# The scans' first loads issued between the stores of dt, in other tiles, with the square root first

### What does this kernel compute?

```python
x = x + conv_branch(groupnorm(x))                      # 32 groups of 3 channels
# in conv_branch:
xz = x @ in_proj_w.T                                   # 96 -> 2 * 192
xc, z = jnp.split(xz, 2, axis=-1)
xc = silu(depthwise_conv_3x3(xc) + conv_b)             # 192 channels, L = 4096 tokens
x0 = xc.reshape(b, d, L)                               # by rows
x1 = xc.transpose(0, 1, 3, 2).reshape(b, d, L)         # by columns
xs = stack([x0, x1, x0[..., ::-1], x1[..., ::-1]], 1)  # 4 directions
dts, Bs, Cs = split(einsum('bkdl,kcd->bkcl', xs, x_proj_w), [r, r + n], axis=2)   # r = 6, n = 16
dts = softplus(einsum('bkrl,kdr->bkdl', dts, dt_projs_w) + dt_projs_b)
As = -exp(A_logs)
# scan over l, state hs of 192 x 16 per direction:
dA = exp(dt[..., None] * As)
hs = hs * dA + (dt * xt)[..., None] * Bt[:, :, None, :]
y  = einsum('bkdn,bkn->bkd', hs, Ct)                   # then + xs * Ds
# the directions are summed, layer norm, * silu(z), @ out_proj_w.T
...
```

### Which lines change?

In stage 1, SyncE now issues all stores of dt, and between them the loads of the scans' first three tiles: x2 and ccol after the stores of xs, the four pairs of reps, and dt2. The tiles that they fill (dt2, x2, u, ccol, state, d_diag) now lie in the tensor early, which in stage 1 holds the input and the padded image and later x1 and tiles of the last stages; the slices of dt move to arena and reps. The waits at the end of stage 1 for its stores are gone; each scan, load or write that needs a store waits for it itself. In stage 1 the square root comes first on ScalarE, Aneg and d_diag are made at the start of phase2, and the first convolution is issued after four of the early projections. Tiles of later stages are placed in early too, which leaves their operations as they are (not shown).

```diff
+DT_RING = 3
+REP_RING = 6
+UP = 3
+EARLY = L + CT * PAD * PAD
...
+        "early": sb("early", [128, EARLY]),
         "x_loaded": sem("x_for_z_loaded"),
-        "late_stored": [sem(f"dt_late_stored_{n}") for n in range(6)],
+        "dt_stored": [sem(f"dt_stored_{n}") for n in range(8)],
+        "xs_stored": [sem(f"xs_stored_{c}") for c in range(NSEG)],
+        "rows_stored": [sem(f"rows_stored_{c}") for c in range(NSEG)],
+        "cols_stored": sem("xs_cols_stored"),
+        "rows_cols_stored": sem("rows_cols_stored"),
+        "dt_loaded": [sem(f"dt_loaded_{n}") for n in range(DT_RING)],
+        "x_loaded_at": [sem(f"x_loaded_{n}") for n in range(DT_RING)],
+        "rep_loaded": [sem(f"rep_loaded_{n}") for n in range(REP_RING)],
+        "ccol_loaded": [sem("ccol_loaded_even"), sem("ccol_loaded_odd")],
...
+def scan_inputs(keep):
+    early = keep["early"]
+    taken = [0]
+    def part(count):
+        taken[0] += count
+        return early[:, taken[0] - count:taken[0]]
+    return {
+        "dt2": part(DT_RING * SEG).rearrange("p (r t) -> p r t", r=DT_RING),
+        "x2": part(DT_RING * SEG).rearrange("p (r t) -> p r t", r=DT_RING),
+        "u": part(UP * 2 * SEG).rearrange("p (r m t) -> p r m t", r=UP, m=2),
+        "ccol": part(2 * NG * NI * NTB).rearrange("p (s g n b) -> p s g n b", s=2, g=NG, n=NI),
+        "state": part(DB * NG * NP),
+        "d_diag": part(DB * DW)[0:DW, :].rearrange("p (b c) -> p b c", b=DB),
+        "reps": keep["reps"][:, :].rearrange("p (r m t) -> p r m t", r=REP_RING, m=2),
+    }
+def fetch_dt(sp, keep, dts, tile, order, first, tokens):
+    slot = tile % DT_RING
+    for ni in range(NI):
+        sp.dma_start(scan_inputs(keep)["dt2"][ni * DW:(ni + 1) * DW, slot, :], dts[order, first:first + DW, tokens]
+                     ).then_inc(keep["dt_loaded"][slot], 16)
+def fetch_x(sp, keep, xs, tile, order, db, tokens):
+    slot = tile % DT_RING
+    for ni in range(NI):
+        sp.dma_start(scan_inputs(keep)["x2"][ni * DW:(ni + 1) * DW, slot, :], xs[order, db * DW:(db + 1) * DW, tokens]
+                     ).then_inc(keep["x_loaded_at"][slot], 16)
+def fetch_reps(sp, keep, rows, slot, k, j, tokens):
+    for m in range(2):
+        for ni in range(NI):
+            row = (k // 2) * 2 * NSTATE + (2 * j + m) * NI + ni
+            sp.dma_start(scan_inputs(keep)["reps"][ni * DW:(ni + 1) * DW, slot, m, :],
+                         rows[k % 2, row:row + 1, tokens].broadcast_to([DW, SEG])).then_inc(keep["rep_loaded"][slot], 16)
+def fetch_ccol(sp, keep, rows, parity, k, tokens):
+    first = (k // 2) * 2 * NSTATE + NSTATE
+    source = rows[k % 2, first:first + NSTATE, tokens].rearrange("(g n m) (i r) -> n i g m r", g=NG, m=NI, r=TB)
+    for np in range(NP):
+        for g in range(NG):
+            sp.dma_start(scan_inputs(keep)["ccol"][np * TB:(np + 1) * TB, parity, g, :, :], source[np, :, g]
+                         ).then_inc(keep["ccol_loaded"][parity], 16)
...
-        HL = L // 2
-        dt_halves = [[early[:, 0:HL], keep["arena"][:, 4 * L:4 * L + HL]], [early[:, HL:L], keep["arena"][:, 4 * L + HL:5 * L]]]
-        dt_tiles = [None, None, keep["arena"][:, 3 * L:4 * L],
-                    keep["arena"][:, 0:L], keep["arena"][:, L:2 * L], keep["arena"][:, 2 * L:3 * L]]
+        dt_tiles = [keep["arena"][:, 0:L], keep["arena"][:, 3 * L:4 * L], keep["arena"][:, L:2 * L],
+                    keep["arena"][:, 2 * L:3 * L], keep["arena"][:, 4 * L:5 * L], keep["reps"][:, 2 * L:3 * L]]
...
+        def projection(n):
+
+            if n < CT * FIRST:
+                return n % FIRST, n // FIRST
+            return n // CT, n % CT
+
+        def projections_for(j):
+
+            return (j + 1) * FIRST if j < CT else CT * chunks_for(j // CT)
...
             for c in range(NSEG):
                 for t in range(CT):
                     sp.wait_ge(silu_done, c * CT + t + 1)
-                    sp.dma_start(xs[0, t * HALF:(t + 1) * HALF, c * SEG:(c + 1) * SEG], by_rows[:, t, c * SEG:(c + 1) * SEG]).then_inc(stored, 16)
+                    sp.dma_start(xs[0, t * HALF:(t + 1) * HALF, c * SEG:(c + 1) * SEG], by_rows[:, t, c * SEG:(c + 1) * SEG]
+                                 ).then_inc(keep["xs_stored"][c], 16)
                 if c:
                     sp.wait_ge(rows_out, 4 * c)
-                    sp.dma_start(rows[0, :, (c - 1) * SEG:c * SEG], xd[0:DTS, (c - 1) * SEG:c * SEG]).then_inc(stored, 16)
+                    sp.dma_start(rows[0, :, (c - 1) * SEG:c * SEG], xd[0:DTS, (c - 1) * SEG:c * SEG]
+                                 ).then_inc(keep["rows_stored"][c - 1], 16)
             for t in range(CT):
                 sp.dma_start(xs[1, t * HALF:(t + 1) * HALF, :], by_cols[:, t, :]).then_inc(cols_stored, 16)
+            first_tokens = ds(0, SEG)
+            sp.wait_ge(keep["xs_stored"][0], 16 * CT)
+            fetch_x(sp, keep, xs, 0, 0, 0, first_tokens)
+            sp.wait_ge(keep["rows_stored"][0], 16)
+            fetch_ccol(sp, keep, rows, 0, 0, first_tokens)
             sp.wait_ge(rows_out, 2 * NCH)
-            sp.dma_start(rows[0, :, (NSEG - 1) * SEG:], xd[0:DTS, (NSEG - 1) * SEG:]).then_inc(stored, 16)
-            sp.dma_start(rows[1, :, :], xd[DTS:2 * DTS, :]).then_inc(stored, 16)
-            for n in range(2):
+            sp.dma_start(rows[0, :, (NSEG - 1) * SEG:], xd[0:DTS, (NSEG - 1) * SEG:]).then_inc(keep["rows_stored"][NSEG - 1], 16)
+            sp.dma_start(rows[1, :, :], xd[DTS:2 * DTS, :]).then_inc(keep["rows_cols_stored"], 16)
+            for c in range(NSEG):
+                sp.wait_ge(keep["xs_stored"][c], 16 * CT)
+            sp.wait_ge(rows_mm, NCH)
+            sp.wait_ge(dtr_mm, 2)
+
+            def store_half(n):
                 _, q, b = group(n)
                 sp.wait_ge(dt_done, n + 1)
-                sp.dma_start(dts[0, q * 128:(q + 1) * 128, b * BATCH:(b + 1) * BATCH], dt_halves[q][b]).then_inc(stored, 16)
+                sp.dma_start(dts[0, q * 128:(q + 1) * 128, b * BATCH:(b + 1) * BATCH], dt_tiles[q][:, b * BATCH:(b + 1) * BATCH]
+                             ).then_inc(keep["dt_stored"][n], 16)
+
+            def store_tile(tile):
+                o, q = divmod(tile, ZQ)
+                sp.wait_ge(dt_done, 2 * (tile + 1))
+                sp.dma_start(dts[o, q * 128:(q + 1) * 128, :], dt_tiles[tile]).then_inc(keep["dt_stored"][tile + 2], 16)
+
+            fetch_reps(sp, keep, rows, 0, 0, 0, first_tokens)
+            store_half(0)
+            store_half(1)
+            fetch_reps(sp, keep, rows, 1, 0, 1, first_tokens)
+            sp.wait_ge(keep["dt_stored"][0], 16)
+            fetch_dt(sp, keep, dts, 0, 0, 0, first_tokens)
+            store_half(2)
+            fetch_reps(sp, keep, rows, 2, 0, 2, first_tokens)
+            store_half(3)
+            fetch_reps(sp, keep, rows, 3, 0, 3, first_tokens)
+            fetch_dt(sp, keep, dts, 1, 0, DW, first_tokens)
+            fetch_x(sp, keep, xs, 1, 0, 1, first_tokens)
+            store_tile(2)
+            store_tile(3)
+            sp.wait_ge(keep["dt_stored"][1], 16)
+            fetch_dt(sp, keep, dts, 2, 0, 2 * DW, first_tokens)
+            fetch_x(sp, keep, xs, 2, 0, 2, first_tokens)
+            store_tile(4)
+            store_tile(5)
             sp.wait_ge(late_loaded, 16 * LATE)
-            sp.wait_ge(cols_stored, 16 * CT)
...
-            dve.wait_ge(d_summed, 2)
-            for db in range(DB):
-                nc.vector.tensor_scalar(keep["d_diag"][:, db, :], keep["ident"][0:DW, 0:DW], Dsum[:, 2, db:db + 1],
-                                        None, ALU.mult)
...
-            nc.scalar.preload_act_table_set("natural_log_exp_and_others")
-            act.wait_ge(late_loaded, 16 * LATE)
-            nc.scalar.activation(keep["Aneg"][:, :], keep["Aneg"][:, :], ACT.Exp).then_inc(rate_exp, 1)
             nc.scalar.preload_act_table(ACT.Sqrt)
-            act.wait_ge(rate_exp, 1)
-            nc.scalar.activation(keep["Aneg"][:, :], keep["Aneg"][:, :], ACT.Copy, scale=-1.0)
+            act.wait_ge(setup, 1)
+            act.wait_ge(stat_mm, 2)
+            nc.scalar.activation(gsd[:, :], pmix[0:C, 2, 1:2], ACT.Sqrt, bias=eps[:, :]).then_inc(sd_done, 1)
+            nc.scalar.preload_act_table(ACT.Silu)
             act.wait_ge(w_loaded, 16 * WEIGHTS)
             for t in range(CT):
                 for tap in range(PE_TAPS):
                     nc.scalar.activation(diag[:, t, tap, :], keep["ident"][0:HALF, 0:HALF], ACT.Copy,
                                          scale=taps[:, t, tap:tap + 1]).then_inc(diag_done, 1)
-            act.wait_ge(setup, 1)
-            act.wait_ge(stat_mm, 2)
-            nc.scalar.activation(gsd[:, :], pmix[0:C, 2, 1:2], ACT.Sqrt, bias=eps[:, :]).then_inc(sd_done, 1)
-            nc.scalar.preload_act_table(ACT.Silu)
-
-            def take_projection(e):
-                for t in range(CT):
-                    n = e * CT + t
-                    act.wait_ge(proj_mm, n + 1)
```

(188 more changed lines are left out.)

42 lines of the change are left out of this document (22 added, 20 removed).

### Where does the old version spend its time?

One profiled execution on the slowest core, in us unless ns is written; L12 is line 12 of the kernel. 1 busy time (PEld: TensorE's weight loads), 2 busy tenths in 40 slices (PEclk: granted clock), 3 DMA queues, 4 the chain that ended last, 5 costly groups with the idle time before them and its releaser, 6 DMA issues. The chain is left out here.

```text
span 1319.3 us, 39452 instructions; the slowest of 8 cores (1312.0 to 1319.3 us)
## 1 busy us (share of the span) xinstructions
PE 971.6 (74%) x16950; PEld 731.3 (55%) x16950; DVE 1109.4 (84%) x984; ACT 955.2 (72%) x1371; POOL 1034.5 (78%) x365
## 2 busy tenths in 40 slices
PE   5985026787878686768678787877887878789775
PEld 2331015675767575656566665666666656665463
DVE  2980047999999899999999899998999999996877
ACT  3448116888878697978888887987897978797234
POOL 0000049999999999999999999999999999973204
PEclk9999558899989899999999988998999999899866
DMA  3129985748484847575766868576666787511001
GB/s 73 36 64 290 292 172 128 166 95 175 92 167 97 160 108 168 118 147 119 140 118 151 165 119 162 134 156 125 150 152 150 160 141 153 103 37 34 1 1 48
DMA packets 133460, 167.12 MB, mean 127 GB/s; under 512 B 99654, under 2 KB 101414, under 8 KB 132006
## 3 DMA queue, kind: packets, MB, share of 16 engines
q1 hardware_dynamic: 132422, 154.12, 54.8%
q10 hardware_dynamic: 864, 10.49, 2.4%
HBM read 132.56 MB, written 31.98 MB: 125 GB/s over the span
## 5 line engine op out<-in xcount | busy, mean ns | idle before, releaser
L758 POOL TENSOR_TENSOR u<-dtx,reps 128x2048 f32<-128x2048 f32 x192 | 881.1, 4659 | 15.8 <-DMA reps<-rows 13.6
L806 DVE TENSOR_TENSOR_SCAN arena<-dA,state,u 128x1024 f32<-128x1024 f32 x288 | 657.4, 2330 | 32.9 <-POOL u L758 22.9
L926 PE MATMUL pT<-ident,arena 128*128 128x128 f32 x3072 | 482.2, 304 | 150.4 <-ACT hT L863 74.5
L857 ACT ACTIVATE dA<-dt,Aneg 128x1024 f32<-128x1024 f32 x384 | 431.6, 1124 | 162.9 <-DVE arena L806 135.0
L926 PEld LDWEIGHTS pT<-ident,arena 128*128 128x128 f32 x3072 | 405.5, 197 | 216.0 <-ACT hT L863 99.9
L863 ACT ACTIVATE hT<-pT 128x512 f32<-128x512 f32 x768 | 417.5, 595 | 54.4 <-PE pT L926 53.6
L939 PE MATMUL ybank<-hT,arena 128*32 128x64 f32 x12288 | 282.9, 229 | 125.8 <-ACT hT L863 91.3
L939 PEld LDWEIGHTS ybank<-hT,arena 128*32 128x32 f32 x12288 | 204.3, 113 | 195.1 <-ACT hT L863 125.7
L806 DVE TENSOR_TENSOR_SCAN arena<-dA,u 128x1024 f32<-128x1024 f32 x96 | 213.6, 2272 | 62.7 <-POOL u L758 60.8
L747 POOL TENSOR_TENSOR dtx<-dt,x 128x1024 f32<-128x1024 f32 x48 | 118.0, 2459 | 168.6 <-DMA x<-xs 168.6
L788 DVE TENSOR_TENSOR arena<-pmask,ccol 128x512 f32<-128x512 f32 x128 | 80.8, 672 | 6.0 <-PE ybank L939 5.9
(11 more groups left out here) (149 smaller groups left out, 560.2 us busy)
## 6 DMA issues: line engine op xcount, KB each, us to landing
reps<-rows SPq DMA_DIRECT2D x256, 256.0 KB, 8.0
dt<-dts SPq DMA_DIRECT2D x96, 256.0 KB, 5.1
x<-xs SPq DMA_DIRECT2D x96, 256.0 KB, 5.5
ytok<-yout SPq DMA_DIRECT2D x144, 64.0 KB, 3.5
dts<-arena ACTq DMA_DIRECT2D x4, 2048.0 KB, 28.2
yprev<-ytok SPq DMA_DIRECT2D x96, 64.0 KB, 4.3
xs<-reps SPq DMA_DIRECT2D x8, 384.0 KB, 3.0
xs<-arena SPq DMA_DIRECT2D x2, 1536.0 KB, 12.8
```

The lines of the kernel that those rows point to most:

```text
L758: nc.gpsimd.tensor_tensor(u[:, P % UP, :, :], dtx2[:, X % 2, :].unsqueeze(1).broadcast_to([128, 2, SEG]), reps[:, rep_slot(step, j), :, :] ...
L806: nc.vector.tensor_tensor_scan(h[:, G % HQ, np, turn], dA[:, U % 2, turn], u[:, U // 2 % UP, U % 2, turn], state[:, col:col + 1] if step % ...
L857: nc.scalar.activation(dA[:, U % 2, :], dt2[:, X % DT_RING, :], ACT.Exp, scale=keep["Aneg"][:, col:col + 1]).then_inc(exp_done, 1)
L926: last = nc.tensor.transpose(pT[:, n % 2, m * 128:(m + 1) * 128], quad[:, 4 * b + m:NP * SEG:TB], keep["ident"][:, :])
```

### What were the times without the change?

| | |
|---|---|
| time, median of 3 runs | 1322.33 us (1321.32 to 1325.1) |
| the profiled execution's own time | 1321.05 us |
| its span on the slowest core | 1319.3 us (cores: 1312.0 to 1319.3) |
| busy, VectorE / GpSimd (POOL) | 1109.4 us (84%) / 1034.5 us (78%) |
| busy, TensorE / ScalarE | 971.6 us (74%) / 955.2 us (72%) |
| POOL, u (L758), 192 times | 881.1 us busy, 4659 ns each, 15.8 us idle before it |
| POOL, dtx (L747), 48 times | 118.0 us busy, 2459 ns each, 168.6 us idle before it |
| SyncE's wait for the store of p_early at the end of stage 1 | 25.9 us |
| bytes moved | 167.12 MB, mean 127 GB/s |

### What did the forecast say?

The prediction took the stretch as bound by DMA, then by POOL: the second tile's u near 183 instead of 201.87, 18 to 19 us earlier, gave 1304 us, range 1289 to 1318.

### What happened to the run time?

The edit saved 1.4% of the run time.

The changed kernel takes 1303.93 us (median of 4 runs, 1300.43 to 1306.98) against 1322.09 us for the kernel before in the same rounds (1321.32 to 1325.1). The ratio is 0.9858, 95% interval 0.9828 to 0.9888, that is 18 us less. The profiled execution took 1302.97 us; its slowest core has a span of 1301.3 us.

The account below looks back on a forecast made before the run.

Parts of the forecast that it names:

- What counts is when POOL reaches the second tile without gaps: Start of the scans: POOL never idles from the second tile's u to 260 us, so that u's start, 201.87 before, decides.
- Without gaps it takes 20.5 us from the first dtx to the mark: POOL's first scan tile: one dtx of 2.34 plus four u of 4.5, some 20.5 us where it took 35.9.
- The stage ends near 161, when SyncE has issued all but what its queue holds: End of stage 1: SyncE leaves once all is issued; with the last 9 MB still under way, scans start near 161.
- Stores near 340 GB/s and loads at 178, so the bytes end near 188 and the last 9 MB take 27 us: One queue from near 99 us: 17 MB of stores take 50 us, 7 MB of loads 39, ending near 188.
- The new start gives 3.5 us to all that follows: Start of stage 1: earlier square root and first convolution bring the first tap from 32.22 to near 27; 3.5 us counted.
- After the second tile nothing more is gained or lost: Scans after the second tile's u: POOL never idles from there to 260 us, so the lead of 18 to 19 us stays.
- The forecast of 18 to 19 us for the mark: Second tile's u on POOL: near 183 instead of 201.87, so 18 to 19 us earlier.
- The strongest way to the other side, that two queues mix loads and stores better than one: End of stage 1: queue takes only 2 MB ahead, stage ends near 187, u near 208, 1328 us; slower had chance 0.05.
- The upper bound of the gain, some 30 us: Scans: if issue never stalls, the scan into arena's third quad part waits for a store landing near 175; at most 30 us.

### Why was the prediction right, and where its steps failed?

The forecast was 1304 us, and 1303.93 was measured. The main cause was named: the first loads of the scans go ahead of the stores, and the first stage may end with the stores under way, so POOL finds its data and works through the first tile without gaps. That the number fits this closely is luck: three sizes in it missed, and the misses cancelled: the count of operations in POOL's first tile, the rate of the last stores, and the idle time of POOL later in the scans.

The mark used below is the start of two u: the first tile's fourth and the second tile's first. POOL makes the second tile's dtx just before them, after the first tile's third u. The mark was at 201.87 us and is at 180.28; the second tile's own first u starts some 4.6 us behind it in both kernels.

- **What counts is when POOL reaches the second tile without gaps.** Right. POOL's operations kept their durations (u 4.66 us before, 4.68 now), its waits for reps (13.6 us) and for x2 of the second tile (about 4 us) went, and its first product started 3.8 us earlier: together 21.4 of the 21.6 us.
- **Without gaps it takes 20.5 us from the first dtx to the mark.** Mis-sized. The sum had one dtx and four u; ahead of the mark lie two dtx and three u, and they took 18.1 us (the 35.9 us of before, set beside it, did end at the mark). With 18.1 the same working gives the mark near 180.6, where 183 was forecast and 180.28 measured, and a time near 1301 us.
- **Both halves are needed.** The prediction treated them as one. With the loads issued at the start of the scans again, still without a wait for the stores, the kernel took 0.9957 of the time before, where the change as a whole takes 0.9858: the loads' place is worth about 13 of the 18 us. With the loads where they are and the wait for the stores put back, it took 1343.1 us (one run) against 1327.67 before: POOL started at 202.34 instead of 162.19. So with that wait kept, the rest of the change is a loss of 15 us against the kernel before.
- **The stage ends near 161, when SyncE has issued all but what its queue holds.** Right in the mechanism and in this size: the last issue was at 160.65 to 161.6 and POOL began at 162.19. By 162.1 the DMA engines had moved 32.0 us x 240 GB/s + 31.1 x 216 = 14.4 MB since 99 us, of the 24 MB, so that about 10 were under way; 9 were assumed.
- **Stores near 340 GB/s and loads at 178, so the bytes end near 188 and the last 9 MB take 27 us.** These rates were too high together. The last store was issued at 160.65 and took 37.0 us to land, so the bytes ended near 197.7, and 36 us of transfers, a few small loads of the scans among them, were still to come when the stage ended:

```profile
99.00:197.70 98.70, 37.03 (x426) 18.81 (x424) 35.46 (x23) 47.24 (x46) 35.43 (x10) 0.64 0.94 252
```

  252 GB/s over the whole stretch, where the forecast's 24 MB in 89 us are 270. Stretches full of stores went at 328 GB/s (162 to 180 us), the mixed stretch before at 216. An end 10 us later and 9 us more under way cancel, and so the stage's end came out at 161. The late landing itself cost nothing here: SyncE alone waited for it (18.7 us), for loads that POOL on this core never waited for.
- **The new start gives 3.5 us to all that follows.** The traces of the changed kernel bear it out; the times can't resolve it. On the same core (core 0) the first tap came 5.9 us earlier (27.01 instead of 32.92) and the last one ended 4.0 us earlier (92.73 instead of 96.77). SyncE's store of xs by columns follows it, at 99.01 instead of 103.05, and from there to the end of the stage SyncE waits for no engine in the changed kernel, only 7.2 us for its first store of dt. With the old start put back into the changed kernel, this store came at 103.4 instead of 100.3 (medians of the eight cores, one execution each), POOL began at 166.0 instead of 162.2, and the mark was at 184.1 instead of 180.3, 3.8 us later. The times, 0.9863 (0.9826 to 0.9900) against 0.9858, don't show these 3.8 us and don't exclude them. Added alone to the kernel before, the new start gave 0.9968 (0.9944 to 0.9992), 1 to 7 us, though the median mark moved from 201.6 to 201.3 only.

  One path did not keep the gain: the first tile of dt on ScalarE started at 105.52 before and at 105.53 in the changed kernel. TensorE's granted clock is why; windows of core 0, first before, then changed:

```profile
95.00:100.00 5.00, 3.04 (x7) 0.87 (x5) 1.74 (x2) 3.17 (x4) 0.00 (x0) 1.00 0.28 90
100.00:105.00 5.00, 4.84 (x28) 1.41 (x28) 0.00 (x0) 4.84 (x8) 0.00 (x0) 1.00 0.55 125
```

```profile
95.00:100.00 5.00, 5.00 (x11) 1.46 (x13) 0.00 (x0) 4.69 (x8) 0.00 (x0) 0.55 0.37 101
100.00:105.00 5.00, 5.00 (x24) 1.27 (x20) 0.00 (x0) 1.68 (x3) 0.00 (x0) 0.50 1.02 296
```

  At the upper level (2.4 GHz, 1.00) before, at or near the lower one (1.2 GHz, 0.50) now, the small matmuls for rows and dt took the 4 us back. The other cores say the same. From the end of the last tap to the first tile of dt it took 8.7 to 8.8 us on every core that held 1.00 between 93 and 106 us, 9.6 us at 0.87, and 12.8 us at 0.61 to 0.73, in both kernels. In the changed kernel two of the eight cores held 1.00; before, six did. The median start of the first dt tile is 105.6 us before and 105.5 in the changed kernel. This is not the new start's doing alone: with the old start in the changed kernel two of eight cores held 1.00, and with the new start in the kernel before four did. And it did not hold the changed kernel's SyncE, which issued the store of the first half tile of dt at 121.51, 14 us after that was ready (107.5).
- **After the second tile nothing more is gained or lost.** The step was that POOL never idles from there, and it was not quite so. On the slowest core POOL waited for the scan on VectorE:

```profile
POOL early L834 <- DVE arena L883: 8.1, 10, 1.1
```

  Before it was 2.2 us on the slowest core. From the mark to the start of the last u it took 979.8 us (1160.1 - 180.28) where it took 973.9 (1175.8 - 201.87), so 5.9 us were given back (the slowest core is another one in each profile); the stages behind were 2.3 us shorter (141.2 instead of 143.5). 21.6 - 5.9 + 2.3 gives the 18.0 us by which the spans differ. On the other cores this wait is 0 to 7.1 us, and by the medians of the eight cores 3 us were given back. VectorE in turn waited for ScalarE's dA, 18.4 us on the slowest core instead of 7.1; why is open. The forecast of 18 to 19 us for the mark (measured 21.6) and this loss cancelled, and the number came out closer than its steps deserved.
- **The strongest way to the other side, that two queues mix loads and stores better than one.** Measured, it is the reverse. With the stores of dt in ScalarE's queue and the loads in SyncE's, the kernel took 0.9969 of the time before (0.9938 to 1.0001): the DMA engines moved more (254 GB/s instead of 216), but stores first, and POOL could not start before 181.32. The one queue in a chosen order is what makes the loads land first. (ScalarE's last tile of dt also waited 21.6 us there for a store of SyncE's; its share of the loss is open.)

The upper bound of the gain, some 30 us, was argued from a scan that would have to wait for a store of dt if SyncE's issuing never stalled; this was not tested.

### What carries over to other kernels?

At a seam between two stages with the DMA engines full, ask in which order the bytes of the two stages land, not how many there are: loads that the next stage starts with belong ahead of the last stage's stores, in the same queue. Such an order pays only if the stage's end does not wait for those stores, which takes buffers that the next stage's first work does not touch. A gain of a few microseconds ahead of the seam has to be followed to the engine that ends the stage, here SyncE with its issues: on another path the granted clock took 4 us of it back, on some cores and not on others, and it cost nothing. And count the operations between two marks in the order in which the program issues them.

### What did the runs show of the hardware that was not expected?

VectorE stands still while POOL works, for one kind of operation. The three products for d_diag (64 x 64) took 0.57 us together in stage 1 of the kernel before, with POOL idle. At the start of the scans:

```profile
L889 DVE TENSOR_SCALAR early<-ident,small x3: 238/2394/4485, 162.2 to 164.7; 64x64 f32<-64x64 f32 x3
```

The shortest, the median and the longest take 0.24, 2.39 and 4.49 us. The latter two are the lengths of POOL's dtx (2.34) and of one u (about 4.5) that run at that time, and on the other seven cores they are the same within 5 ns. By the Trainium skill, page "SBUF — State Buffer", section "Who interferes with whom", a tensor_scalar of VectorE can need a port pair that it shares with GpSimd, and whoever comes second waits for the whole instruction of the other; the trace agrees. Here it cost nothing, since the first scan needs the first u, which ends at 169.1, and the scan started at 169.31. The scans beside the same u take 2.28 us as ever.

The time that SyncE needs to issue went up with what was queued ahead and beside: eight loads of ccol of 8 KB each took 4.41 us before, 8.72 us in the changed kernel, 14.67 with the stores of dt in ScalarE's queue and 22.42 when issued behind all stores.
